# An attention layer on eight cores: the moves of the first and last unit, the rotation tables and the order of the opening are changed

## What was changed

The diff, cut to its core:

```diff
-START = [("K", 0, 0), ("K", 0, 1), ("Q", 0), ("K", 0, 2), ("K", 0, 3)]
-TABLES = [("TS", 2), ("TS", 3), ("TC", 2), ("TC", 3)]
-SECOND = [("Q", 1), ("K", 1, 0), ("K", 1, 1)]
...
-GROUP_1 = [("K", 1, 2), ("K", 1, 3), ("WV", 0), ("WV", 1)]
-GROUP_2 = [("V", 0, 0), ("V", 0, 1), ("V", 0, 2)]
-GROUP_3 = [("V", 0, 3), ("T", 0, 0), ("T", 0, 1), ("T", 0, 2), ("T", 0, 3)]
-GROUP_4 = [("T", 1, 0), ("T", 1, 1), ("T", 1, 2), ("T", 1, 3), ("K", 2, 0), ("K", 2, 1), ("Q", 2)]
-GROUP_5 = [("K", 2, 2), ("K", 2, 3), ("K", 3, 0)]
-GROUP_6 = [("K", 3, 1), ("Q", 3), ("K", 3, 2), ("K", 3, 3)]
+START = [("K", 0, 0), ("K", 0, 1), ("Q", 0), ("K", 0, 2)]
+COSINES = [("TC", 0), ("TC", 1), ("TC", 2)]
+SECOND = [("K", 0, 3), ("Q", 1), ("K", 1, 0), ("K", 1, 1)]
+
+GROUP_1 = [("WV", 0), ("K", 1, 2), ("V", 0, 0)]
+GROUP_2 = [("K", 1, 3), ("V", 0, 1), ("V", 0, 2), ("V", 0, 3)]
+GROUP_3 = [("T", 1, 0), ("T", 1, 1), ("T", 1, 2), ("T", 1, 3)]
+GROUP_4 = [("K", 2, 0), ("K", 2, 1), ("Q", 2), ("WV", 1), ("K", 2, 2), ("K", 2, 3)]
+GROUP_5 = [("K", 3, 0), ("Q", 3), ("K", 3, 1)]
+GROUP_6 = [("K", 3, 2), ("K", 3, 3)]
 GROUP_7 = [("V", 1, 0), ("V", 1, 1)]
-BY_DVE = [("WV", 0), ("WV", 1), ("V", 0, 2), ("T", 0, 0), ("T", 0, 1), ("T", 1, 1)]
+BY_DVE = [("TC", 0), ("TC", 1), ("V", 0, 1), ("V", 0, 2), ("WV", 1)]
...
-        work.append(both + ([("Q", kp)] if m and kp < NPAIR else []))
+        work.append(both + ([("Q", kp)] if m == 0 and 3 < kp < NPAIR else []))
...
-            for c in range(4):
-
-                sp.dma_start(sel[32 * c:32 * c + 32].rearrange("p (g w) -> p g w", g=4),
-                             bass.AP(tensor=a["ident"].tensor, offset=a["ident"].offset,
-                                     ap=[[P, 32], [0, 4], [1, 32]])).then_inc(sel_in, 16)
...
             def move(u):
 
-                if u >= LAST:
+                if u > LAST:
                     return
-                sp.wait_ge(squares, squares_of(u) - 1)
                 if u >= 2:
                     sp.wait_ge(pv_done, u - 1)
-                else:
+                elif u == 1:
                     sp.wait_ge(proj_done, done_at["T", 1, 3])
                 for r in range(4):
-                    if r == 2:
-                        sp.wait_ge(squares, squares_of(u))
-                    for i in range(4):
-                        sp.dma_start(pM[32 * r:32 * r + 32, u % 2, :, i].rearrange("p h n q -> p h (n q)"),
-                                     prob_all[32 * i:32 * i + 32, u % 2, :, MV * r:MV * r + MV]
-                                     ).then_inc(moved[u % 2][r // 2], 16)
-
-            sp.wait_ge(xT_in[3], 16)
+                    if r % 2 == 0:
+                        wait_for_squares(sp, u, r)
+                    for i in range(2 if u == LAST else 4):
+                        if u in TURNED:
+                            sp.dma_start(pM[32 * r:32 * r + 32, u % 2, 0, i].rearrange("p n q -> p (n q)"),
+                                         prob_all[32 * i:32 * i + 32, u % 2, 0, MV * r:MV * r + MV]
+                                         ).then_inc(moved[u % 2][r // 2], 16)
+                        else:
+                            sp.dma_start(pM[32 * r:32 * r + 32, u % 2, :, i].rearrange("p h n q -> p h (n q)"),
+                                         prob_all[32 * i:32 * i + 32, u % 2, :, MV * r:MV * r + MV]
+                                         ).then_inc(moved[u % 2][r // 2], 16)
+
+            rotate_half(sp, 0, 0)
             for h in range(2):
                 sp.dma_start(wv_rows[D * h:D * h + D], a["wv"][:, h::2, :]).then_inc(wv_in, 16)
-            rotate_half(sp, 0, 0)
             rotate_half(sp, 0, 1)
...
+            move(0)
+            rotate_half(sp, 2, 0)
             move(1)
             rotate_half(sp, 2, 1)
...
+            nc.gpsimd.iota(sel[:].rearrange("p (g w) -> p g w", g=4), [[0, 4], [1, 32]], 0, -1,
+                           allow_small_or_imprecise_dtypes=True).then_inc(picked, 1)
+            pool.wait_ge(picked, 1)
+            for c in range(4):
+                rows = slice(32 * c, 32 * c + 32)
+                nc.gpsimd.tensor_scalar(sel[rows, :], sel[rows, :], -32.0 * c, None, ALU.is_equal).then_inc(picked, 1)
+            pool.wait_ge(picked, 5)
...
-                    wait_for_all(pe, [("T", h, c) for h in range(2) for c in range(4)])
-                elif u < LAST:
-                    for part in range(2):
-                        pe.wait_ge(moved[u % 2][part], 128 * (moves_before(u) + 1))
+                    pe.wait_ge(tables_act, 6)
+                    wait_for_all(pe, [("T", 1, c) for c in range(4)])
+                for part in range(2):
+                    pe.wait_ge(moved[u % 2][part], 128 * (u // 2 + 1))
                 for n in range(NB):
                     if u == LAST and n % 4 == 0:
-                        for h in range(2):
-                            wait_for_turned(pe, h, n // 4)
+                        pe.wait_ge(turned_out, n // 4 + 1)
                     for h in range(2):
                         mm = nc.tensor.matmul(o_ps[D * h:D * h + D, 0:P], v_sb[pair % V_RING][:, n, D * h:D * h + D],
                                               pM[:, u % 2, h, :, n, :], start=(n == 0), stop=(n == NB - 1))
                 mm.then_inc(pv_done, 1)
...
+            def turn_last():
+
+                pe.wait_ge(exp_done, 2 * LAST + 2)
+                pe.wait_ge(biased, 2 * STEPS)
                 for c in range(4):
-                    if h == 0:
-                        pe.wait_ge(biased, 2 * STEPS)
-                    else:
-                        wait_for_turned(pe, 0, c)
                     for i in range(4):
                         n = 4 * c + i
                         mm = nc.tensor.transpose(
                             sc_ps[:, c, P * i:P * i + P],
-                            mixed[h][:, P * n:P * n + P], ident[:])
+                            mixed_last[:, P * n:P * n + P], ident[:])
                     mm.then_inc(turned, 1)
...
-            for c in range(2):
+            for c in range(4):
                 table(sc_ps[:, c], sel_sin, sin_q, c)
             pe.wait_ge(cosines, 2)
-            for c in range(2):
-                table(sc_ps[:, 2 + c], sel, cos_q, c)
+            for job in COSINES:
+                project(job)
+            table(o_ps[:], sel, cos_q, 3)
...
-            nc.tensor.matmul(o_ps[:, 0:Q], sel[:], tq_rhs[:, 0:Q], start=True, stop=True)
-            nc.tensor.matmul(o_ps[:, Q:2 * Q], sel_sin[:], tq_rhs[:, Q:2 * Q], start=True, stop=True
+            pe.wait_ge(tables_act, 1)
+            nc.tensor.matmul(sc_ps[:, 0, 0:Q], sel[:], tq_rhs[:, 0:Q], start=True, stop=True)
+            nc.tensor.matmul(sc_ps[:, 0, Q:2 * Q], sel_sin[:], tq_rhs[:, Q:2 * Q], start=True, stop=True
                              ).then_inc(tables_done, 1)
-            for job in TABLES:
-                project(job)
...
+            pe.wait_ge(tables_act, 5)
             score(0)
             pe.wait_ge(ident_in, 16)
             pe.wait_ge(wv_in, 32)
-            for job in GROUP_1:
+            for job in GROUP_1[:2]:
                 project(job)
+            wait_for_all(pe, GROUP_1[:1])
+            pe.wait_ge(xM_done, 4)
+            project(GROUP_1[2])
             score(1)
-            pe.wait_ge(proj_dve, 2)
-            pe.wait_ge(xM_done, 4)
             for job in GROUP_2:
                 project(job)
             score(2)
             for job in GROUP_3:
                 project(job)
             score(3)
-            for job in GROUP_4[:4]:
+            pe.wait_ge(wk_in, 32)
+            for job in GROUP_4:
                 project(job)
             score(4)
-            pe.wait_ge(wk_in, 32)
-            for job in GROUP_4[4:]:
+            times_v(0)
+            for job in GROUP_5[:2]:
                 project(job)
-            times_v(0)
             score(5)
-            for job in GROUP_5:
-                project(job)
+            project(GROUP_5[2])
             score(6)
             for job in GROUP_6 + GROUP_7:
                 project(job)
...
+                    if u == 2 and h == 1:
+                        dve.wait_ge(exp_done, 2)
                     else:
-                        dve.wait_ge(moved[u % 2][half], 128 * moves_before(u))
+                        dve.wait_ge(moved[u % 2][half], 128 * (u // 2))
...
+                if u > LAST or (u == LAST and h == 1):
...
-            for job in BY_DVE[:2]:
-                empty(job)
             for h in range(2):
                 bias_and_maximum(1, h)
-            empty(BY_DVE[2])
+            for job in BY_DVE[2:4]:
+                empty(job)
+            turn_squares(0, 0, 0, HALF)
             for h in range(2):
                 bias_and_maximum(2, h)
-            for job in BY_DVE[3:5]:
-                empty(job)
+            turn_squares(0, 0, HALF, S)
             invert(0)
             for h in range(2):
                 bias_and_maximum(3, h)
-            empty(BY_DVE[5])
...
```

(144 more changed lines are left out.)

74 lines of the change are left out of this document (28 added, 46 removed).

## What the kernel has to compute

```python
qkv = x @ qkv_w.T                                   # x: 2048 x 128, 16 heads of 64
q = _rope(q, cos(ang), sin(ang)); k = _rope(k, cos(ang), sin(ang))
scores = einsum('bhqd,bhkd->bhqk', q, k) * SCALE
kb = -p * log1p(a * abs(pos[None, :] - pos[:, None]))
attn = softmax(scores + kb, axis=-1)
out = einsum('bhqk,bhkd->bhqd', attn, v) @ out_w.T
x = layernorm(x + out)
x = layernorm(x + x @ sign(ffn_weight).T)
```

## Where the time went without the edit

| | |
|---|---|
| time, median of 2 runs | 261.79 us (261.10 to 262.47) |
| time of the profiled execution, its span on the slowest core | 261.88 us, 260.0 us |
| spans of the 8 cores | 250.9 to 260.0 us |
| granted TensorE clock, core 4 (the slowest), cores 0 to 3 | 0.864, 0.960 to 0.968 |
| PE busy | 242.8 us (93%) |
| VectorE busy | 190.2 us (73%) |
| ScalarE busy | 160.5 us (62%) |
| GpSimd busy | 117.0 us (45%) |
| packets of the queue that carries all SyncE transfers | 69.7% of the 16 DMA engines' span |

### One profiled run, no edit

The page is one execution under the profiler, slowest core; times in us unless marked ns, Lnnn a source line. Parts: engine busy times, 40 slices in busy tenths (PEclk is TensorE's granted clock), DMA queues, the critical chain, the costliest instruction groups (busy, mean ns, idle before and its releaser), DMA issues. The chain is left out here.

```text
span 260.0 us, 4796 instructions; the slowest of 8 cores (250.9 to 260.0 us)
## 1 busy us (share of the span) xinstructions
PE 242.8 (93%) x1788; PEld 157.2 (60%) x1788; DVE 190.2 (73%) x311; ACT 160.5 (62%) x201; POOL 117.0 (45%) x57
## 2 busy tenths in 40 slices
PE   7999898999999999999999999999999997978972
PEld 3333465654775767576665757575757573757961
DVE  5878876868594877859593959587788796984535
ACT  2679685959297635765395638764596273618331
POOL 4240499009860994099405980299209940000000
PEclk9997999988888888888888888888888897999996
DMA  4695740099979988996799788977899877767000
GB/s 94 156 219 164 184 104 0 20 225 216 209 172 221 211 185 203 228 189 148 183 223 206 164 187 191 221 175 177 205 225 211 196 173 181 176 141 181 14 3 20
DMA packets 25894, 42.90 MB, mean 165 GB/s; under 512 B 5904, under 2 KB 9360, under 8 KB 25232
## 3 DMA queue, kind: packets, MB, share of 16 engines
q1 hardware_dynamic: 24816, 40.80, 69.7%
q10 hardware_dynamic: 1056, 1.80, 3.0%
HBM read 3.66 MB, written 0.13 MB: 15 GB/s over the span
## 5 line engine op out<-in xcount | busy, mean ns | idle before, releaser
L640 DVE CUSTOM_DVE_ANT_0 prob_t<-sc_ps,toe_t 128x1024 f32<-128x1024 f32 x64 | 76.6, 1212 | 45.1 <-PE sc_ps L431 22.5
L875 ACT ACTIVATE prob_t<-prob_t,neg_max_t,neg_p_t 128x2048 f32<-128x2048 f32 x28 | 58.4, 2087 | 38.2 <-DVE neg_max_t L648 38.2
L431 PE MATMUL sc_ps<-raw_t 64*128 64x512 f32 x256 | 73.6, 698 | 4.8 <-DVE neg_max_h_t L640 4.7
L373 POOL TENSOR_TENSOR raw_t<-raw_t,rope_t_t 128x1152 f32<-128x1152 f32 x14 | 36.9, 2636 | 84.4 <-DMA rot_t<-raw_t 84.4
L451 PEld LDWEIGHTS o_ps<-pM_t,v_t 128*64 128x64 f32 x1024 | 63.3, 151 | 12.3 <-issue 12.0
L662 DVE STREAM_TRANSPOSE prob_t<-prob_t 128x1024 f32<-128x1024 f32 (+1 forms) x42 | 65.6, 1586 | 3.6 <-ACT prob_t L875 3.6
L451 PE MATMUL o_ps<-pM_t,v_t 128*64 128x128 f32 x1024 | 67.5, 297 | 0.0
L394 PEld LDWEIGHTS g_ps<-wv_t,xM_t 128*128 128x128 f32 x256 | 35.2, 213 | 17.9 <-issue 17.9
L431 PEld LDWEIGHTS sc_ps<-raw_t 64*128 64x128 f32 x256 | 26.1, 211 | 29.0 <-issue 28.6
L390 PE MATMUL g_ps<-xT_t,wk_t 128*128 128x512 f32 x64 | 38.1, 703 | 0.5 <-DMA wq_t<-wqT 0.5
L394 PE MATMUL g_ps<-wv_t,xM_t 128*128 128x128 f32 x256 | 38.2, 304 | 0.0
(11 more groups left out here) (94 smaller groups left out, 131.8 us busy)
## 6 DMA issues: line engine op xcount, KB each, us to landing
pM_t<-prob_t SPq DMA_DIRECT2D x224, 128.0 KB, 2.7
rot_t<-raw_t SPq DMA_DIRECT2D x20, 288.0 KB, 4.3
rot_t<-raw_t SPq DMA_DIRECT2D x20, 144.0 KB, 3.2
xT_t<-xT ACTq DMA_DIRECT2D x4, 256.0 KB, 6.8
rot_t<-raw_t ACTq DMA_DIRECT2D x4, 144.0 KB, 3.6
v_t<-wv SPq DMA_DIRECT2D x2, 256.0 KB, 4.0
wo_t<-wo SPq DMA_DIRECT2D x2, 256.0 KB, 4.7
wk_t<-wkT SPq DMA_DIRECT2D x1, 384.0 KB, 4.5
```

Of the source, the lines that this page charges most:

```text
L373: nc.gpsimd.tensor_tensor(r, r, half_of(cos_t, half), ALU.mult).then_inc(pool_step, 1)
L431: mm = nc.tensor.matmul(sc_ps[:, 2 * h + c], k[rows, qt, HALF:HK], k[rows, half, W * c:W * c + W], start=True, stop=True)
L640: vec.tensor_tensor_reduce(prob[u % 2][h][:, HALF * half:HALF * half + HALF], sc_ps[:, 2 * h:2 * h + 2].rearrange("p a b -> p (a b)"), toe ...
L875: sca.activation(to, scores, ACT.Exp, bias=neg_max[:, u % 2, h:h + 1], scale=neg_p[:, 2 * (u // 2) + h:2 * (u // 2) + h + 1], accum_out=ro ...
```

## Measured

Run time went down by 2.0%.

| | before | changed |
|---|---|---|
| median of all runs | 262.38 us (10 runs, 258.81 to 265.02) | 258.56 us (11 runs, 253.94 to 263.85) |
| ratio to before, 95% interval | | 0.9796 (0.9697 to 0.9895) |
| profiled execution: time, span of the slowest core | 261.88 us, 260.0 us | 254.58 us, 252.8 us |
| its cores | 250.9 to 260.0 us | 247.4 to 252.8 us |
| granted TensorE clock of its slowest core | 0.864 | 0.952 |

The kernel became faster by 1.1 to 3.0%. The ratio leaves out runs in which one die is clocked lower than the other; the medians hold all runs.

The account below looks back on a forecast made before the run. The prediction took each unit's move from prob to pM, issue plus landing before scores overwrite the buffer, as the bound. 261.8 us less 1.9 (opening) less 1.0 (end) gave 258.9 us, between 255.6 and 262.4.

Parts of the forecast that it names:

- The sum: Whole kernel: 261.8 us less 1.9 for the opening less 1.0 for the end is 258.9 us.
- The opening: Start of the kernel: scores 2 us earlier, unit 1's move near 48 us instead of 50.04; gain 1.5 to 2 us.
- SyncE's queue ahead of it: Opening: 16 half-size transfers of unit 0 and four of a rotation, 12 us from 35.5, ending near 48 us.
- the condition that unit 1's own squares would be ready: Opening: the gain of 1.5 to 2 us holds only if unit 1's squares are ready by about 48 us.
- The stall of TensorE that was feared: Opening: unit 0's product waits for its transfers, unit 1's move starts 2 us later, the end gives nothing: 264 us.
- The bound of the loop: Steady loop: a move's issue (10.4 us) and landing (2.57), before scores overwrite its buffer, set the cycle.
- The logarithm ahead of the output copy: Steady loop: swapping the two changes the order on ScalarE alone; given no gain.
- A loop that stays as it is: Steady loop: it keeps the cycle of moves, so no gain was forecast there.
- The end: Last units: with one head turned, unit 14's product may start at 241.7 us, unit 15's transfers land at 246.8; gain about 1 us.

## Review

### Why the prediction was right in its sum, and where it missed

The measured gain has two causes of about the same size, and the forecast had only one of them. The first is the end, where TensorE turns one head in place of two for the last unit: put alone on the kernel before, it took 261.27 us for 262.30, a ratio of 0.9892 (0.9831 to 0.9954), and the mean span of the cores with a granted clock above 0.93 fell by 1.7 us over all executions (252.4 for 254.1). The second came in with the new opening but acts mostly in the steady part: the changed kernel with its end undone took 258.40 us for 262.30, a ratio of 0.9915 (0.9834 to 0.9996), and a span 2.4 us shorter (251.6), and in the changed kernel's profiled execution the stretch between unit 1's and unit 14's move is 1.3 us shorter (170.9 for 172.2). What shortens it is in part shown only by traces, as told below. Which of the two is larger these intervals leave open.

- **The sum.** The forecast was 258.9 us for 261.8, a ratio of 0.989, between 255.6 and 262.4. Measured were 258.56 us and a ratio of 0.9796 (0.9697 to 0.9895). The direction holds and the time lies in the range. That the medians come so near to the forecast is luck: by the ratio the gain is about twice the forecast 1.1%, and of the two terms that were summed only the end's, 1.0 us, was measured as such. The opening's 1.9 us were 0.2, and 1.3 us in the steady part and 1.0 us by the clock in the last scores stood in for them.
- **The opening, 1.9 us forecast from an earlier start of unit 1's move.** This is the term that failed. The first half of it came true: the selection made on chip and the shuffle ahead of the values' weights brought the first scores from 22.87 to 21.28 us. But unit 1's move starts at 49.28 us for 49.50, 0.2 us earlier. Two steps failed. SyncE's queue ahead of it was to be done near 48 us from an estimated start at 35.5; unit 0's transfers start at 36.7 on the mean, right behind the loads of `wo` and `xq` (on core 0 its squares had waited 0.7 us), and with the shuffle behind them the queue is done at 49.1. And the condition that unit 1's own squares would be ready failed: its exponential starts at 43.51 us for 43.46, since two transposes of unit 0 (1.24 us each) entered VectorE's order, and on ScalarE a logarithm of 2.13 us and three copies of pair 2's keys and queries now stand ahead of it, behind which it starts 1.2 us after its maximum was ready. The squares are ready at 49.2, and the move starts 0.1 us after the later of the two. The stall of TensorE that was feared, with unit 1's move 2 us later, isn't seen.
- **The bound of the loop.** The prediction said that a move, its landing and the scores that overwrite its buffer form the cycle that sets the loop. That was read in the last moves, 215 to 228 us, and holds only there. From unit 2's to unit 12's move, SyncE's issues follow each other without a pause while the squares wait for up to 6.3 us (unit 10 on core 0); the stretch is 232 issues and the gaps between them. With 20 of these issues, those of the shuffles, given to ScalarE the others got longer, and the stretch from unit 6's move to unit 14's saved 1.7 us where 8.6 were due. So around a shuffle the work of the transfers seems to bound, with the DMA engines 0.85 to 0.95 busy, and in the moves between, at 0.58 us for an issue of 64 KB and 0.60 for one of 128 KB, the issuing; this split is argued from the trace and not shown by a run.
- **The logarithm ahead of the output copy, for which nothing was forecast.** Right: with this and the query projection's place undone, the stretch is 171.0 us for 170.9; with both added to the kernel before and the end, 172.3 for 172.0.
- **A loop that stays as it is.** Missed by 1.3 us, which made up for a part of the opening. The four kernels with the new opening take 169.9 to 171.0 us from unit 1's move to unit 14's, the three with the old one 172.0 to 172.3. SyncE's issues sum to 157.3 us for 158.8, for the same 232 transfers: the excess over 0.62 us of the few long ones is 19.1 for 20.5 us, and the gaps are 13.6 for 13.4. Most of it lies between the moves of units 10 and 11 (13.73 us for 14.81): with the old opening a 16 KB packet of an instruction queue falls among unit 10's transfers on 18 of 18 cores and one issue takes 1.7 us on the mean in place of 0.6; with the new one this is so on none of 28, for the packet falls at the next shuffle, where issues are long anyway. It is a matter of where the packets fall and not of an earlier start, and so it is luck too; that they are the cause rests on the overlap in the traces, for no run moved them alone. The other 0.3 us is the balance of small differences both ways, the largest between the moves of units 9 and 10 (12.27 us for 12.91), and stays open. The shuffle that ScalarE issued beside unit 1's move was tried: given back to ScalarE, the stretch stayed at 170.7 us.
- **The end, 1.0 us forecast.** From unit 15's exponential to its product it takes 1.00 us less, by the mechanism that was named: unit 14's product starts 1.4 us earlier, and unit 15's then waits for the last transfers, 0.4 us on the mean and 1.3 us on the slowest core. Where the end was changed alone it didn't wait, and the stage took 1.6 us less. With the end undone those 13.63 us came back to the hundredth. Another 1.03 us, between the first and the third bias of unit 15, was not forecast. It isn't work that was taken away: the matmuls of the last scores took 3.39 us on core 0 before, at a granted clock of 0.57 (mostly the level of 1.2 GHz), and 1.99 us after, at 1.00 (2.4 GHz), each after a pause of TensorE of 1.8 us. The mean of that stage runs from 4.65 to 5.68 us over seven kernels whose instructions there are the same, and on each of their cores it is 2.53 us plus the time of these matmuls, so I don't count it as a gain of the change.

### What to carry to other kernels

Read what bounds a loop in its middle, and compare each buffer's ready time with the start of the transfer that uses it: if the transfer starts right behind the one before it and the data waited, earlier compute gains nothing. Look for single long issues in a queue that otherwise issues evenly, and lay the packets of the instruction queue beside them before giving the credit to the edit: added instructions far ahead can move such an issue. An earlier start of a stage is worth only what reaches the next shared resource; follow the lead instruction by instruction and look for the copies that stand ahead of the one on the path. Giving transfers to another engine's queue doesn't make them cheaper where the two share the DMA engines, and the waits that come with them then stand in that engine's way.

### What the runs showed of the hardware

- An issue of a 128 KB move takes 0.60 us, and this is steady over hundreds of them. Behind the four 288 KB transfers of a shuffle it isn't: the last of the four takes 1.35 us and the next two of the move 1.30 and 1.15 us, on all cores and at each of the five shuffles, in all seven kernels in which SyncE issues them.
- Away from the shuffles SyncE's issue of a transfer is long, 1.2 to 2.5 us, only where it overlaps a 16 KB packet of the queue that the profile lists as q8 instruction: 360 of 361 such issues, on 46 cores of seven kernels. There are 11 of these packets in the 232 issues between the moves of units 1 and 14. With another opening most of them stay within a few issues of where they were, and one moved from about the 173rd issue to about the 185th, behind a shuffle; between the moves of units 10 and 11 this goes with 13.73 us for 14.81, some 120 us after the edits.
- An issue of a 64 KB transfer takes about as long as one of 128 KB, 0.58 us for 0.60.
- ScalarE's issues beside SyncE's lengthen both: 1.0 us each for the four of a shuffle, and 3.5 us more for the 16 of a move.
- The same pause of TensorE, 1.8 us, is followed by the lower clock on some cores and not on others: a step of scores then takes 3.39 us at a granted clock of 0.57, or 1.99 at 1.00.
